# A macaron block on one core: the last whole float32 product split, the loop's logits in column strips, two small jobs moved between engines

### Which function is being tuned?

```python
relu2 = lambda h: jax.nn.relu(h) ** 2
def ffn(x):                                    # tokens x 128
    scores = sigmoid(x @ Wg.T)                 # tokens x 16
    topk_idx, topk_w = route(scores, bias)     # 2 of 4 groups, then 4 experts; weights normalised, times 2.5
    cw = zeros.at[tokens, topk_idx].add(topk_w)
    hid = relu2(einsum('th,eih->eti', x, W1))  # 16 experts, 64 wide
    y = einsum('eti,ehi->eth', hid, W2)
    out = einsum('eth,te->th', y, cw)
    return out + relu2(x @ Ws1.T) @ Ws2.T      # the shared expert, 128 wide
x = x + 0.5 * ffn(layernorm(x))
x = x + attention(layernorm(x))                # 8 sequences of 1024 tokens
x = x + 0.5 * ffn(layernorm(x))
```

### What was edited?

Four things change in the feed-forward stages. The second product of chunk 5 is split as the other eight, which gives ScalarE one more square and GpSimd one more low half for each group. The loop's logits are computed with `wgT` (padded to 32 columns) as the weights and the tokens as what moves, each of the four token tiles into its own 32 partitions of PSUM; ScalarE copies this to SBUF, and TensorE transposes it. The relu of the shared chunk goes from VectorE to ScalarE. The low half of the tokens in the loop goes from GpSimd to VectorE. The sync queue and the waits count accordingly. The core of the diff:

```diff
-    WHOLE = (5,)
+        EP = P // TG
+        wgT = sb("wgT", [P, EP])
+        lgT = sb("lgT", [P, P])
+        strips_ps = psum[:, 6, 2 * P:3 * P]
...
# GpSimd
                 def lo_part(m, j):
-                    if j % NCH in WHOLE:
-                        return
                     pool.wait_ge(F.sq_done, m + 1)
...
-                            if c == 6 and not last:
-                                x_lo_part(g + 2, u)
# ScalarE
+                def lgT_copy(g):
+                    sc.wait_ge(F.lgT_done, g - PREP + 2)
+                    wait(sc, F.lg_done, g)
+                    copy(lgT[:], strips_ps).then_inc(F.lgT_copied, 1)
...
+                def relu(g, m, j):
+                    sc.wait_ge(F.up_done, m + 1)
+                    nc.scalar.activation(s_sb[:, j % RING, :], up_ps[j % HB], ACT.Relu).then_inc(F.relu_done, 1)
...
-                    if j % NCH not in WHOLE:
-                        nc.scalar.activation(g_hi[:, j % RING, :], s_sb[:, j % RING, :], ACT.Square)
+                    nc.scalar.activation(g_hi[:, j % RING, :], s_sb[:, j % RING, :], ACT.Square)
...
+                            if c == 2 and not last:
+                                lgT_copy(g + 3)
                             if c == 3 and not last:
-                                sigmoid(g + 3, 1 - u, lg_ps)
+                                sigmoid_of_strips(g + 3, 1 - u, lg_ps)
...
+                            if c == NC - AHEAD:
+                                relu(g, i * (UN * NCH) + j + AHEAD, j + AHEAD)
# VectorE
                 def gate(i, c, m, j, u):
+                    if c == NC:
+                        return
...
-                        ins = nc.vector.tensor_scalar(s_, h_, 0.0, None, ALU.max)
...
+                def x_lo_part(g, u):
+                    v.wait_ge(F.xhi_done, g + 1)
+                    tt(x_lo[:, u, :], x_f[:, u, :], f32(x_hi[:, u, :]), ALU.subtract).then_inc(F.xlo_done, 1)
...
+                                if c == 7:
+                                    x_lo_part(g + 2, u)
# TensorE
+                def logit_strips(g, u, wT_copied):
+                    pe.wait_ge(F.xf_done, g + 1)
+                    wait(pe, F.sig_done, g)
+                    wait(pe, F.wT_done, wT_copied)
+                    for t in range(TG):
+                        ins = mm(strips_ps[t * EP:(t + 1) * EP, :], wgT[:], x_f[:, u, t * P:(t + 1) * P], start=True, stop=True)
+                    ins.then_inc(F.lgT_done, 1)
+
+                def logits_transpose(g):
+                    pe.wait_ge(F.lgT_copied, g - PREP + 2)
+                    nc.tensor.transpose(lg_ps, lgT[:], ident[:]).then_inc(F.lg_done, 1)
...
-                    if c in WHOLE:
-                        pe.wait_ge(F.sq_done, m + 1)
-                        mm(o_ps[u], w2_f[:, WHOLE.index(c), :], g_f[:, j % RING, :], start=(c == 0),
-                           stop=(c == NCH - 1)).then_inc(F.down_done, 1)
-                        return
-                    pe.wait_ge(F.glo_done, g * (NCH - len(WHOLE)) + sum(k not in WHOLE for k in range(c + 1)))
+                    pe.wait_ge(F.glo_done, m + 1)
...
-                            if c == 2 and not last:
-                                logits(g + 3, 1 - u, lg_ps, wT_copied=g + 2)
+                            if c == (2 if phase == 1 and first and u == 0 else 1) and not last:
+                                logit_strips(g + 3, 1 - u, wT_copied=g + 2)
+                            if c == 3 and not last:
+                                logits_transpose(g + 3)
```

More of the change, by code:

```diff
@@ L55, in __init__ @@
         self.xlo_done = sem(tag + "xlo_done")
+        self.lgT_done = sem(tag + "lgT_done")
+        self.lgT_copied = sem(tag + "lgT_copied")
         self.lg_done = sem(tag + "lg_done")
@@ L70, in __init__ @@
         self.s_done = sem(tag + "s_done")
+        self.relu_done = sem(tag + "relu_done")
         self.sq_done = sem(tag + "sq_done")
@@ L150, in macaron_kernel @@
         w2_lo = sb("w2_lo", [P, NCH, D], F32R)
-        w2_f = sb("w2_f", [P, len(WHOLE), D])
-        wgT = sb("wgT", [P, E])
+        EP = P // TG
+        wgT = sb("wgT", [P, EP])
+        lgT = sb("lgT", [P, P])
         qkT = sb("qkT", [P, 2, P])
@@ L277, in nothing, with gated @@
             pass
+        def gated(eng, F, g, c):
+            if isinstance(g, int) and g < 0:
+                return
+            if c < NC:
+                eng.wait_ge(F.s_done, NC * g + c + 1)
+            else:
+                eng.wait_ge(F.relu_done, g + 1)
         block = ctx.enter_context(nc.Block())
@@ L308, in spread @@
                         if n == 0:
-                            sp.wait_ge(FF[0].s_done, NG * NCH)
+                            sp.wait_ge(FF[0].s_done, NG * NC)
                         else:
@@ L312, in spread @@
                     if not (isinstance(n, int) and n < 2):
-                        sp.wait_ge(F.s_done, NCH * (n - 2) + NC)
+                        sp.wait_ge(F.s_done, NC * (n - 2) + NC)
                     for half in range(2):
@@ L347, in _ @@
             nc.gpsimd.memset(neg_half[:], -0.5).then_inc(const_done, 1)
+            nc.gpsimd.memset(wgT[:, E:], 0.0).then_inc(wgT_copied, 1)
             pool.wait_ge(self_done, 2)
@@ L479, in x_hi_copy, with sigmoid_of_strips @@
                     copy(x_hi[:, u, :], x_f[:, u, :]).then_inc(F.xhi_done, 1)
+                def lgT_copy(g):
+                    sc.wait_ge(F.lgT_done, g - PREP + 2)
+                    wait(sc, F.lg_done, g)
+                    copy(lgT[:], strips_ps).then_inc(F.lgT_copied, 1)
+                def sigmoid_of_strips(g, u, src):
+                    sc.wait_ge(F.lg_done, g + 1)
+                    wait(sc, F.wsum_done, g - 1)
+                    nc.scalar.activation(scores[:, u], src.rearrange("p (t e) -> p t e", t=TG)[:, :, 0:E],
+                                         ACT.Sigmoid).then_inc(F.sig_done, 1)
                 def sigmoid(g, u, src, by_exp=False):
@@ L497, in oT_copy, with square @@
                     copy(oT[:], o_ps[u]).then_inc(F.oT_copied, 1)
-                def square(m, j):
-                    sc.wait_ge(F.s_done, m + 1)
+                def relu(g, m, j):
+                    sc.wait_ge(F.up_done, m + 1)
+                    nc.scalar.activation(s_sb[:, j % RING, :], up_ps[j % HB], ACT.Relu).then_inc(F.relu_done, 1)
+                def square(g, m, j):
+                    gated(sc, F, g, j % NCH)
                     wait(sc, F.down_done, m + 1 - RING)
-                    if j % NCH not in WHOLE:
-                        nc.scalar.activation(g_hi[:, j % RING, :], s_sb[:, j % RING, :], ACT.Square)
+                    nc.scalar.activation(g_hi[:, j % RING, :], s_sb[:, j % RING, :], ACT.Square)
                     nc.scalar.activation(g_f[:, j % RING, :], s_sb[:, j % RING, :], ACT.Square).then_inc(F.sq_done, 1)
@@ L514, in opening @@
                     sc.wait_ge(wgT_done, 1)
-                    copy(wgT[:], lg_ps[:, 0:E]).then_inc(wgT_copied, 1)
+                    copy(wgT[:, 0:E], lg_ps[:, 0:E]).then_inc(wgT_copied, 1)
                     x_copy(0, 0, tr_ps)
@@ L554, in lead @@
                 def lead(c):
-                    square(c, c)
+                    square(0, c, c)
                 def body(i, first, last, extra):
@@ L574, in body @@
                                 x_copy(g + PREP, u, tr_ps)
+                            if c == NC - AHEAD:
+                                relu(g, i * (UN * NCH) + j + AHEAD, j + AHEAD)
                             if not (last and j + AHEAD >= UN * NCH):
-                                square(i * (UN * NCH) + j + AHEAD, (j + AHEAD) % (UN * NCH))
+                                square(g + (c + AHEAD) // NCH, i * (UN * NCH) + j + AHEAD, (j + AHEAD) % (UN * NCH))
                             extra(j)
@@ L685, in weights_hi @@
                 elif w < 4:
-                    for n, c in enumerate(WHOLE):
-                        if c // 4 == w - 2:
-                            copy(w2_f[:, n, :], src[:, (c % 4) * P:(c % 4 + 1) * P])
                     copy(flat(w2_hi, w - 2), src).then_inc(wt_hi, 1)
@@ L931, in gate @@
                 def gate(i, c, m, j, u):
-                    if c % (NC // 2) == 0 and c < NC:
+                    if c == NC:
+                        return
+                    if c % (NC // 2) == 0:
                         v.wait_ge(F.w_loaded[u][c // (NC // 2)], 32 * (i + 1))
@@ L937, in gate @@
                     s_, h_ = s_sb[:, j % RING, :], up_ps[j % HB]
-                    if c < NC:
-                        ins = nc.vector.scalar_tensor_tensor(s_, h_, 0.0, wb[:, u, c, :], ALU.max, ALU.mult)
-                    else:
-                        ins = nc.vector.tensor_scalar(s_, h_, 0.0, None, ALU.max)
-                    ins.then_inc(F.s_done, 1)
+                    nc.vector.scalar_tensor_tensor(s_, h_, 0.0, wb[:, u, c, :], ALU.max, ALU.mult).then_inc(F.s_done, 1)
+                def x_lo_part(g, u):
```

(10 more changed lines are left out.)

### Where does the old version spend its time?

How to read it: one execution, slowest core, us unless ns; L and a number is a source line. 1 busy time by engine, 2 the same in 40 slices (tenths; PEclk the granted TensorE clock), 3 DMA queues, 4 the chain that set the end, 5 groups by cost and what they waited for, 6 DMA issues and landing times.

```text
span 701.2 us, 15091 instructions
## 1 busy us (share of the span) xinstructions
PE 673.3 (96%) x3367; PEld 527.5 (75%) x3367; DVE 567.5 (81%) x2586; ACT 529.6 (76%) x1094; POOL 438.2 (62%) x346
## 2 busy tenths in 40 slices
PE   4799999999999997999999999999999999999997
PEld 4567878888788875787778777778788887888775
DVE  5898998899888985666656678898988998889863
ACT  3578888888888866675566477659888788887875
POOL 3379888998889972000000021148889898898875
PEclk9999999999999999999999999999999999999999
DMA  9856776567765640000000000365776787767782
GB/s 246 196 124 138 162 165 145 124 147 154 162 143 123 152 90 0 1 1 1 0 1 0 0 0 1 71 134 115 158 166 140 166 179 171 165 139 174 166 178 72
DMA packets 53525, 78.37 MB, mean 112 GB/s; under 512 B 5216, under 2 KB 19184, under 8 KB 53488
## 3 DMA queue, kind: packets, MB, share of 16 engines
q1 hardware_dynamic: 51280, 77.36, 50.4%
q10 hardware_dynamic: 2208, 0.59, 0.4%
HBM read 72.70 MB, written 5.24 MB: 111 GB/s over the span
## 4 chain that ended last, share of the span: by engine, by line
PE 78%; DVE 10%; ACT 5%; issue 3%; POOL 1%; DMA 1%; POOLq 0%; DVEq 0%; ACTq 0%
PE psum L1188 18%; PE psum L1190 18%; PE psum L1189 18%; PE psum L1397 7%; PE psum L1227 4%; PE psum L1249 4%; DVE nmax L1068 3%; PE psum L1219 2%; PE psum L1261 2%; PE psum L1386 2%; ACT shared L611 2%; PE psum L1410 2%; DVE zn L1082 1%; DVE s_sb L939 1%; ACT wb L446 1%
## 5 line engine op out<-in xcount | busy, mean ns | idle before, releaser
L379 POOL TENSOR_TENSOR shared_r<-shared,shared_r 128x512 fp32r<-128x512 f32 x256 | 325.9, 1294 | 55.6 <-ACT shared L505 53.5
L939 DVE SCALAR_TENSOR_TENSOR s_sb<-psum,wb 128x512 f32<-128x512 f32 x256 | 175.5, 687 | 46.2 <-PE psum L1190 25.9
L505 ACT ACTIVATE shared<-s_sb 128x512 f32<-128x512 f32 x288 | 178.1, 620 | 28.6 <-DVE s_sb L939 28.6
L504 ACT ACTIVATE shared_r<-s_sb 128x512 fp32r<-128x512 f32 x256 | 159.8, 624 | 45.3 <-DVE s_sb L939 43.5
L1188 PE MATMUL psum<-x_hi,w_hi 128*128 128x512 f32 x288 | 127.2, 442 | 1.0 <-DVE x_sb L1094 0.5
L1190 PE MATMUL psum<-x_hi,w_lo 128*128 128x512 f32 x288 | 114.3, 397 | 0.0
L1189 PE MATMUL psum<-x_lo,w_hi 128*128 128x512 f32 x288 | 113.5, 394 | 0.0
L1188 PE MATMUL psum<-shared_r,w_hi 128*128 128x512 f32 x256 | 109.5, 428 | 0.8 <-POOL shared_r L379 0.7
L1189 PE MATMUL psum<-shared_r,w_hi 128*128 128x512 f32 x256 | 101.2, 395 | 0.0
L1190 PE MATMUL psum<-shared_r,w_lo 128*128 128x512 f32 x256 | 101.0, 395 | 0.0
L362 POOL TENSOR_TENSOR a_rstd<-a_mv,neg_half 128x8 f32<-128x8 f32 x8 | 13.1, 1636 | 116.4 <-DVE a_mv L758 116.4
(11 more groups left out here) (166 smaller groups left out, 1301.5 us busy)
## 6 DMA issues: line engine op xcount, KB each, us to landing
wb<-scratch SPq DMA_DIRECT2D x128, 512.0 KB, 8.3
out<-x_sb SPq DMA_DIRECT2D x16, 256.0 KB, 9.8
x_sb<-in_L_attn_x SPq DMA_DIRECT2D x4, 256.0 KB, 6.1
scratch<-wT SPq DMA_DIRECT2D x32, 32.0 KB, 1.9
w_raw<-in_L_ffn_W ACTq DMA_DIRECT2D x1, 512.0 KB, 5.8
w_raw<-in_L_ffn_W SPq DMA_DIRECT2D x1, 512.0 KB, 6.7
w_raw<-in_L_ffn_Ws ACTq DMA_DIRECT2D x1, 64.0 KB, 8.6
w_raw<-in_L_ffn_Ws SPq DMA_DIRECT2D x1, 64.0 KB, 7.2
```

Source lines behind the costliest of these rows:

```text
L379: nc.gpsimd.tensor_tensor(g_lo[:, j % RING, :], g_f[:, j % RING, :], g_hi[:, j % RING, :].bitcast(F32), ALU.subtract).then_inc(F.glo_done, 1)
L504: nc.scalar.activation(g_hi[:, j % RING, :], s_sb[:, j % RING, :], ACT.Square)
L505: nc.scalar.activation(g_f[:, j % RING, :], s_sb[:, j % RING, :], ACT.Square).then_inc(F.sq_done, 1)
L939: ins = nc.vector.scalar_tensor_tensor(s_, h_, 0.0, wb[:, u, c, :], ALU.max, ALU.mult)
```

### How long did it take before?

| | before |
|---|---|
| time, median of 3 runs (us) | 703.11 (702.98 to 703.29) |
| the profiled execution's own time, and its span (us) | 702.95, 701.2 |
| TensorE busy (us, share of the span) | 673.3, 96% |
| VectorE | 567.5, 81% |
| ScalarE | 529.6, 76% |
| GpSimd | 438.2, 62% |
| chain that ended last, by engine | TensorE 78%, VectorE 10%, ScalarE 5% |

### Faster or slower?

The edit cost 1.9% of the run time.

The changed kernel takes 716.13 us (714.71 to 718.22, 6 runs), the kernel before 703.18 us in the same runs: 1.0188 times as long, 95% interval 1.017 to 1.0207. It is slower by 13 us.

The account below looks back on a forecast made before the run. TensorE was taken to bound the feed-forward loops: split (5.4 us) and logits (10 us) give 15 us, so 688 us. About half is lost in waits for ScalarE: 696 us, 8 times in 10 between 688 and 709 us.

Parts of the forecast that it names:

- TensorE has no more slack: Feed-forward steady loops: TensorE is busy 179.98 of 180 us, so less TensorE time shortens a group unless another engine fills.
- the forecast 13.9: Feed-forward loops: the group length in us if TensorE alone set the time, against 14.5 before; 688 us for the kernel.
- The split of the last whole product: TensorE, second product of chunk 5: 0.70 us split against 0.87 whole, 0.17 us less a group, 5.4 us over 32 groups.
- Four strips and a transpose: TensorE, the loop's logits: an estimated 0.45 us instead of 0.81, 0.36 us less a group, 10 us over 28 groups.
- VectorE's work is even: VectorE in the loops: a relu of 0.69 us goes and a subtraction of that size comes.
- ScalarE would get 13.9 us of work a group: ScalarE in the loops: 12.5 us a group plus square, relu and copy, 13.9 at most; waits lose about half the gain.
- The strongest way to slower: Strips run one after another, 0.87 us, and ScalarE delays copy and squares: 0.3 us more a group, 711 us; slower 0.24.

### Why was the prediction wrong?

The main cause: the relu of the shared chunk was moved out of a place where VectorE waits and into a stretch in which ScalarE works without a break and others wait for it. Moved back alone, with all else of the change left in, the kernel takes 699.8 us instead of 716.1; moved alone, in the kernel before, it costs 9.8 us (712.8 against 703.0).

- **TensorE has no more slack, so what shortens TensorE's work shortens a group, until another engine fills up: right for every second group.** With the relu back on VectorE TensorE is busy for 179.15 of 180 us, but the kernel is only 3 us faster than before, not 15. From 526 to 656 us groups of 14.00 us, close to the forecast 13.9 (its own terms give 13.97), alternate with groups of 14.65 to 15.41 us. What lengthens these isn't shown.
- **The split of the last whole product saves 0.17 us a group: about right.** Measured in the same way over some 20 groups the whole product takes 0.86 us; the three that replace it take 0.70 us.
- **Four strips and a transpose take 0.45 us instead of 0.81: too hopeful.** The strips take 0.55 us, the transpose 0.10 us when its input is there, against 0.86 us for the logits before (1.29 us with the four transposes beside them, which take 0.43 us). That saves 0.21 us, not 0.36. With its waits for the copy the transpose takes 0.27 us on average, over 22 groups, even with the relu back on VectorE, which uses most of this saving up. The strips do run side by side: one after another they would have been a whole product's 0.86 us. The Trainium skill, TensorEngine Tiling (Array Packing), section Tiling Modes, says that tiles work independently and that a change of the tiling drains the engine. The 0.55 us against a quarter of 0.86 us agree with both statements of the Trainium skill; the change-over wasn't measured by itself.
- **VectorE's work is even, as a relu of 0.69 us goes and a subtraction of that size comes: wrong.** The subtraction has two inputs in SBUF, meets GpSimd's and took 1.37 us in the median. It adds to the loss: cut to one column, with the relu still on ScalarE, it gives 9 us back (707.2 us). By itself it isn't the cause, for with the relu back on VectorE it stays, with a median of 1.19 us, and the kernel is faster than before.
- **ScalarE would get 13.9 us of work a group and be as full as TensorE, and half of the gain would be lost in waits for it: the step that failed.** The sum was right (167.69 us in 180, 13.9 us in a group of 15.0), but not the price: the waits were to cost some 8 us (696 instead of 688 us), and the relu alone costs 9.8 us in the kernel before and 16.3 us in the changed one. An unused relu of the same size, in a gap of ScalarE's, left ScalarE busier still (173.37 of 180 us) and cost nothing (699.0 us). The relu where it was put, ahead of two squares, two normalisations and the tokens' high half, cost the whole gain of 3 us and 13 us more. The prediction asked how full the engines are; it should have asked what waits behind the relu in ScalarE's order, and whether VectorE had the relu for nothing. It had: VectorE waits at that place for routing weights from DRAM, 14.3 us of 180 in the changed kernel, 5.7 us with the relu back.
- **The strongest way to slower: ScalarE, full and in order, holds the copy of the logits and the squares back, 0.3 us a group, 711 us: the half of it on ScalarE came true**, with 0.4 to 0.5 us a group. The half on the strips, one after another, didn't: side by side they take 0.55 us, not 0.87. Nor is the copy of the logits the cause, although TensorE waits for it 0.7 us a group: with the logits as before the wait goes and the kernel stays at 715.4 us.

What stays open is the last link: why ScalarE's waits ahead of its unbroken stretch don't shrink by what the relu adds to it. In the kernel before with the relu alone moved, they shrink in every second group only (1.36 and 2.12 us in turn, against some 2.0 us before), and TensorE waits for GpSimd's low halves, 3.9 us of 180 against 0.5. In the changed kernel a path runs over the tokens' high half and the subtraction; with the high half made one chunk earlier VectorE's wait for it went, TensorE waited for the normalised tokens, and the time was 714.4 us. Another path runs over DRAM: from 500 to 660 us the chain that ended last lies on TensorE alone in the kernel before, and in the changed kernel 23.8% of it is the load of the routing weights. But it is 23.5% too with the relu back on VectorE and the unused one on ScalarE, at 699.0 us, and no run changed that load. Several paths close there, and no run took them apart.

### What carries over to other kernels?

An engine's idle share says how much work it can take, not where. Before moving an operation, find the place in the order of the receiving engine and read the brackets there: if it stands idle just ahead, the work can be free, as the unused relu was here; if it has been working without a break, all that is behind is late by it. And look at what the giving engine did in that slot, for an operation that runs inside another wait may cost nothing where it is. When several parts are changed at once, put each back alone: here one of four parts cost more than the other three gained.

### What did the runs show of the hardware?

- The same subtraction of 128 x 512 float32 numbers, both inputs in SBUF, took VectorE 0.68 us ahead of a GpSimd instruction and mostly 0.9 to 1.4 us when begun during one (median 1.37 in the changed kernel). A small one (128 x 64) took 0.22 us free and up to 2.9 us while GpSimd worked. Such a wait doesn't appear as idle time, but as a longer instruction.
- Four strips of 32 columns, each with 128 moving float32 columns, held TensorE for 0.55 us in all, change-over included; one float32 transpose of 128 x 128 behind a running stream held it for 0.10 us.
